# Keys and values of the context in two 64-row halves at once, with two PSUM banks a step

## The chip, the cores and the metric

The kernel runs on one core of a Trainium2 chip. The metric is device time in microseconds of one execution. PE is the matrix engine, ACT, DVE and POOL are the three engines that compute on rows, and SP issues nearly all DMAs.

## The reference

Sixteen batch elements of 256 tokens (128 wide) pass through two layers. With H = 16 heads of 8 and a context of 1601 rows of 64 per batch element:

```python
x = x + tanh(g_xattn[0]) * xattn0(layernorm(x), ctx)   # causal self-attention + attention over ctx, then Wp, bp
x = x + tanh(g_ffn[0])   * ffn0(layernorm(x))          # two quantised linear layers
x = x + tanh(g_xattn[1]) * xattn1(layernorm(x), ctx)   # attention over ctx, then Wo, bo
x = x + tanh(g_ffn[1])   * experts(layernorm(x))       # eight experts, top two
# in each attention over ctx:
k = ctx @ Wk + bk        # 1601 x 64 by 64 x 128
v = ctx @ Wv + bv
y = softmax(q k^T / sqrt(8)) v      # per head
```

## The kernel before

The work is a software pipeline over batch elements. One **turn** has two phases: phase 0 attends for layer 0 of one batch element (60 slots), phase 1 for layer 1 of the one before (52 slots). A **slot** is one tile of 128 context keys (or of tokens, for the self-attention) for a group of four heads. `TIMETABLE` fixes by hand, for every slot, what else is done in it, and each engine runs its part of the slots strictly in that order:

- PE: `score` of this slot (four matmuls, two per PSUM bank, heads in pairs on array rows 0 to 63 and 64 to 127, L1358), one step of row maxima for a later attention (`maximum`, L1326), `values` of the slot before (L1379), then the slot's names from `BESIDE` (`beside`), then a second step of maxima, if there is one. A slot without names is called a bare slot below.
- ACT: two exponentials of 128x512 (L945, out of the two score banks), `take_values` (yt<-PV, L934) when a group of heads is done, then the names' evacuations.
- DVE: the maxima (L1072) and most of the dense layers' work. POOL: the subtractions that split keys in two parts (`split_keys`, L781), masks. SP: `send_keys` writes `kpart` to DRAM and `send_quad` brings it back into KX (L632, L645), each as one instruction stream in the order of the slots.

ACT's PSUM banks are a ring of three (`ACT_RING`), numbered in the order of `ring_items`: two items per slot for the scores, one for each name that ACT evacuates. `fill_act` makes PE wait until the item three before has been evacuated; `score` asks for both banks before its first matmul.

The names that concern the context, for layer l: `ctxTl.0`, `ctxTl.1` turn the context (transposes into PSUM, ACT copies into `ctxT`, 65 partitions: 64 rows and one of ones that carries the biases). `keyl.0` to `keyl.3` are 512, 512, 512 and 65 key columns; `vall.0` to `vall.3` are 4, 4, 4 and 1 value tiles. Each is one ring item and is computed with `by_columns`, that is with four weight loads of 32 columns each, on four column strips of the array. In float32 every matmul shows as two passes. ACT evacuates a key item by two copies (L905, L906) and a value item by one (L883). The planner `maximum_steps` spreads the maxima over the slots by the vector work (`vector_load`) of the names; `moved_places` gives other slots to the names in the first and last turns.

In steady turns the names stand in these slots: layer 1 in phase 0, val1.0 in 13, key1.0 (with Y0.0) in 15, val1.2 (with Y0.1) in 16, val1.1 in 19, key1.1 (with nT0.3) in 20, val1.3 in 21, key1.2 (with nT0.4) in 22, key1.3 in 24; layer 0 in phase 1, key0.0 (with nT1.1, proj0) in 5, key0.1 in 8, key0.2 in 13, key0.3 and val0.0 in 19, val0.1 in 23, val0.2 and val0.3 in 25.

## Time and profile before

| | us |
|---|---|
| median of 3 runs (range) | 3417.24 (3413.12 to 3419.51) |
| the profiled execution | 3412.89 |
| its span | 3411.2 |
| PE, DVE, ACT, POOL busy | 3146.0, 2754.0, 2539.5, 486.4 |

The span is what lies between the first and the last instruction of the program; 1.7 us of the profiled execution lie around it. The ends of PE's instructions are modelled, and its matmuls are pipelined, so that a busy PE is not a PE at its peak: the starts in a timeline say more than the busy time. Idle time of an engine is put down to what ended it.

### The profile page before, as it was taken

What the parts mean: (1) busy time and instruction counts of PE and PEld (TensorE: products, weight loads), DVE (VectorE), ACT (ScalarE), POOL (GpSimd) and SP (SyncE); (2) the same over time, 40 slices, a digit from 0 to 9 for tenths busy, and PEclk for the clock granted to TensorE, in tenths of its full rate; (3) what the DMA queues carried; (4) which work ended last, traced back from release to release, by engine and by line L of the source; (5) the groups of instructions that cost most, each with busy time, mean ns of one, the idle gap of its engine ahead of it and who ended that gap; (6) DMA issues with size and microseconds to landing.
All of it is one profiled execution on the core that took longest, in us unless ns stands there. A gap on an engine that the chain in (4) does not pass through costs nothing.

```text
span 3411.2 us, 113602 instructions
## 1 busy us (share of the span) xinstructions
PE 3146.0 (92%) x46796; PEld 1727.2 (51%) x46796; DVE 2754.0 (81%) x4687; ACT 2539.5 (74%) x5345; POOL 486.4 (14%) x980
## 2 busy tenths in 40 slices
PE   3888999999999999999999999999999999999887
PEld 1444455555545555555555545455554555545444
DVE  4667888888888888888888888888888888888784
ACT  1666877778787777877777777777878778787765
POOL 2111111111111111111111011111111111111100
PEclk9999999999999999999999999999999999999999
DMA  6313434314243332424323243422424333242210
GB/s 168 106 40 92 121 89 114 95 51 117 82 112 98 99 86 57 123 83 123 90 75 89 82 121 90 114 85 53 117 79 123 89 91 79 81 117 83 86 24 5
DMA packets 126580, 309.55 MB, mean 91 GB/s; under 512 B 18116, under 2 KB 76152, under 8 KB 126072
## 3 DMA queue, kind: packets, MB, share of 16 engines
q1 hardware_dynamic: 126072, 302.29, 31.7%
q8 instruction: 379, 6.21, 0.8%
q14 instruction: 129, 1.06, 0.1%
HBM read 160.08 MB, written 142.15 MB: 89 GB/s over the span
## 4 chain that ended last, share of the span: by engine, by line
PE 63%; ACT 14%; DMA 8%; DVE 8%; issue 6%; POOL 1%; SPq 0%; DVEq 0%; ACTq 0%; POOLq 0%
PE PV L1379 19%; PE ST L1358 16%; PE MX L1326 11%; ACT probs L945 9%; PE ST L1307 7%; PE MX L1307 6%; DMA key_rows<-kpart 5%; DVE mx L1072 4%; DMA KX<-key_rows 3%; ACT wide_a L991 1%; PE MX L1338 1%; PE MX L1332 1%; DVE wide_b L1190 1%; POOL probs L813 1%; ACT kpart L905 1%
## 5 line engine op out<-in xcount | busy, mean ns | idle before, releaser
L945 ACT ACTIVATE probs<-ST 128x512 f32<-128x512 f32 (+2 forms) x3584 | 1916.6, 587 | 595.9 <-PE ST L1358 589.4
L1072 DVE TENSOR_REDUCE mx<-MX 128x2 f32<-128x804 f32 x2048 | 1957.6, 991 | 311.6 <-PE MX L1326 289.8
L1379 PE MATMUL PV<-probs,VX 128*9 128x256 f32 x13312 | 1037.1, 383 | 1.6 <-issue 0.7
L1358 PE MATMUL ST<-QX,KX 64*128 64x256 f32 (+1 forms) x6656 | 799.3, 314 | 112.0 <-ACT probs L945 73.7
L1326 PE MATMUL MX<-KX,QX 62*128 62x402 f32 x4096 | 842.0, 399 | 63.8 <-DMA KX<-key_rows 26.0
L1358 PEld LDWEIGHTS ST<-QX,KX 64*128 64x128 f32 (+1 forms) x6656 | 538.8, 182 | 529.2 <-ACT probs L945 431.6
L1326 PEld LDWEIGHTS MX<-KX,QX 62*128 62x128 f32 x4096 | 405.4, 186 | 362.7 <-issue 147.5
L1379 PEld LDWEIGHTS PV<-probs,VX 128*9 128x9 f32 x13312 | 197.8, 88 | 312.3 <-issue 227.8
L800 POOL CAST npart<-nm 128x8 fp32r<-128x8 f32 x192 | 37.3, 194 | 1153.1 <-DVE nm L1087 874.8
L781 POOL TENSOR_TENSOR kpart<-kpart 128x512 f32<-128x512 f32 (+1 forms) x128 | 132.9, 1038 | 298.2 <-ACT kpart L906 298.1
L813 POOL TENSOR_SCALAR_AFFINE_SELECT probs<-probs 128x512 f32<-128x512 f32 x128 | 81.4, 636 | 647.0 <-ACT probs L945 646.9
L991 ACT ACTIVATE wide_a<-ST,bias_gu 128x256 f32<-128x256 f32 x256 | 107.3, 470 | 85.3 <-PE ST L1307 52.4
L1307 PE MATMUL MX<-down,wide_b 128*32 128x128 f32 x4096 | 139.0, 274 | 10.1 <-DVE wide_b L1190 8.5
L1076 DVE TENSOR_REDUCE mx<-MX 128x4 f32<-128x512 f32 x128 | 88.3, 690 | 61.8 <-PE MX L1338 61.8
L1204 DVE SCALAR_TENSOR_TENSOR acc<-MX,wts,acc 128x128 f32<-128x128 f32 x224 | 68.2, 346 | 83.8 <-PE MX L1307 83.8
L1307 PE MATMUL MX<-xnT,up 128*32 128x256 f32 x2048 | 135.1, 381 | 0.0
L1307 PE MATMUL ST<-xnT,gate 128*32 128x256 f32 x2048 | 135.1, 381 | 0.0
L1307 PEld LDWEIGHTS MX<-down,wide_b 128*32 128x32 f32 x4096 | 113.4, 110 | 39.1 <-DVE wide_b L1190 20.7
L1190 DVE SCALAR_TENSOR_TENSOR wide_b<-MX,bias_gu,wide_a 128x256 f32<-128x256 f32 x256 | 112.1, 480 | 13.4 <-PE MX L1307 9.0
L1307 PE MATMUL ST<-ctxT,wck 65*32 65x512 f32 (+1 forms) x1024 | 115.6, 513 | 1.9 <-ACT ctxT L899 1.7
L1307 PE MATMUL ST<-wcv,ctxT 65*32 65x128 f32 (+1 forms) x3264 | 114.9, 278 | 0.4 <-issue 0.3
L1307 PEld LDWEIGHTS ST<-wcv,ctxT 65*32 65x32 f32 (+1 forms) x3264 | 94.1, 111 | 17.1 <-ACT kpart L906 3.1
(181 smaller groups left out, 2608.7 us busy)
## 6 DMA issues: line engine op xcount, KB each, us to landing
key_rows<-kpart SPq DMA_DIRECT2D x64, 1601.0 KB, 8.5
KX<-key_rows SPq DMA_DIRECT2D x256, 400.2 KB, 5.5
query_rows<-qpart SPq DMA_DIRECT2D x128, 256.0 KB, 2.3
QX<-query_rows SPq DMA_DIRECT2D x64, 256.0 KB, 4.7
ctx<-in_ctx SPq DMA_DIRECT2D x32, 384.0 KB
QS<-query_rows SPq DMA_DIRECT2D x32, 256.0 KB, 6.7
KS<-query_rows SPq DMA_DIRECT2D x32, 256.0 KB, 8.1
max_rows<-nT SPq DMA_DIRECT2D x384, 4.0 KB
```

The lines of the kernel that those rows point to most:

```text
L781: g.tensor_tensor(kpart[1][:, s], kpart[1][:, s], kpart[0][:, s], ALU.subtract).then_inc(kparts_ready, 1)
L813: g.affine_select(out=v, in_=v, pattern=[[0, HQ], [1, P]], compare_op=ALU.is_ge, fill=0.0, base=0, channel_multiplier=-1).then_inc(masked, 1)
L945: a.activation(probs[0:rows, slot % P_RING, half * cols:(half + 1) * cols], act_bank(t, unit)[0:rows, 0:cols], ACT.Exp).then_inc(act_free, 1)
L991: last = a.activation(gb[:, f, :], act_bank(t, name)[:, f * T:(f + 1) * T], ACT.Identity, bias=bias_gu[:, n:n + 1])
L1072: v.reduce_max(mx[:, k, first:first + QT * 4 + 1:QT * 4], banks[:, :, 0:MXW[n % 4]], AX_X).then_inc(dve_free, 1)
L1076: v.reduce_max(out, banks[:, :, 0:PARTS * P].rearrange("p b (r n) -> p b r n", r=PARTS), AX_X).then_inc(dve_free, 1)
L1190: s = v.scalar_tensor_tensor(out=hh[:, f, :], in0=dve_bank(t, name)[:, f * T:(f + 1) * T], scalar=bias_gu[:, n:n + 1], in1=tg[:, f, :], op ...
L1204: s = v.scalar_tensor_tensor(out=acc[:, q, :], in0=dve_bank(t, name)[:, q * C:(q + 1) * C], scalar=wts[:, q, e:e + 1], in1=src[:, q, :], o ...
L1307: last = t_.matmul(out[at:end, :], lhsT[:, at:end], rhs, start=start, stop=stop)
L1326: last = t_.matmul(banks[:, j * CHUNK:j * CHUNK + keys], max_operand(side, h, slice(q * P, (q + 1) * P)), max_operand(KX, h, slice(at, at ...
L1358: last = t_.matmul(banks[half][0:n, pair * (T - lo):(pair + 1) * (T - lo)], score_operand(keys, h, slice(tile * P, tile * P + n)), score_o ...
L1379: last = t_.matmul(PV[32 * j:32 * j + D + 1, lo:T], vals[0:n, tile, h, :], probs[0:n, k % P_RING, at * (T - lo):(at + 1) * (T - lo)], star ...
```

## The change

`ctxT` becomes 128 partitions: the 64 rows of the even key tiles (and of the tail of 65 keys, now tile 6 of 13) on partitions 0 to 63, those of the odd tiles on 64 to 127; the key weights and value weights are loaded twice, once for each half. A key or value step now does both halves: two matmuls (or two rows of tiles) with 64 rows of contraction each, into a bank of the ring each. There are two key steps (512 and 512 columns; 321 and 256) and two value steps (4 and 4 tiles; 3 and 2) per layer instead of four and four. They are plain matmuls of 128 weight columns instead of `by_columns`. On PE and ACT they stand after everything else of their slot, PE's second maximum included; in the ring they take the two numbers after the other names. The turned context is evacuated by one copy of 128 partitions instead of two of 64. The key bias is added by ACT in the evacuation (`activation` with a bias column), the value bias is multiplied with the output weights in the setup and added to the output bias: two operations of DVE, two matmuls, two more of DVE, with waits between. The setup loads four bias columns instead of four bias rows, and the four weight matrices once more. `BESIDE`, the planner's loads (`MORE_LOAD`), the turning of two maxima (`TURN_AFTER`) and the places in the first and last turns (`SHIFTED`, by one to four slots) are altered too.

```diff
-CHUNKS = [(c * CHUNK, min(CHUNK, NK - c * CHUNK)) for c in range(4)]
+TAIL_AT = FULL // 2
+ODD_AT = TAIL_AT * P + TAIL
+HALF_COLUMNS = (ODD_AT, NK - ODD_AT)
+CHUNKS = [[(0, CHUNK), (0, CHUNK)], [(CHUNK, HALF_COLUMNS[0] - CHUNK), (CHUNK, HALF_COLUMNS[1] - CHUNK)]]
+VALUE_TILES = [[(0, 4), (TAIL_AT + 1, TAIL_AT + 5)], [(4, TAIL_AT + 1), (TAIL_AT + 5, KT)]]
...
-    0: ["ctxT1.0", "ln2a", "Y1.3"], 1: ["ln2b"], 2: ["yT1"], 3: ["ctxT1.1"], 4: ["proj1"], 5: ["ln3a"], 6: ["xb1"],
-    8: ["xT1", "ln3b"], 10: ["xT2"], 12: ["qc1"], 13: ["val1.0", "router"], 14: ["route1"], 15: ["key1.0", "Y0.0"],
-    16: ["Y0.1", "val1.2"], 19: ["route2", "val1.1"], 20: ["route3", "key1.1"], 21: ["val1.3"], 22: ["key1.2"],
-    24: ["key1.3"], 28: ["gate0"], 29: ["up0"], 30: ["gate1"], 31: ["prT", "down0", "Y0.2"], 33: ["up1", "gate2"],
-    34: ["down1"], 35: ["Y0.3"], 39: ["up2"], 41: ["gate3"], 42: ["down2", "up3"], 43: ["gate4", "down3"],
-    44: ["Y0.4"], 45: ["up4"], 47: ["down4", "Y0.5"], 49: ["gate5"], 50: ["up5"], 51: ["gate6"], 52: ["down5"],
-    54: ["up6"], 56: ["gate7", "down6"], 57: ["up7"], 58: ["down7"], 59: ["downb", "Y0.6"]}, {
+    0: ["ctxT1.0", "ln2a", "Y1.3"], 2: ["yT1"], 3: ["ctxT1.1", "ln2b"], 4: ["proj1"], 5: ["ln3a"], 6: ["xb1"],
+    8: ["ln3b"], 10: ["xT2", "xT1"], 12: ["qc1"], 13: ["val1.0", "router"], 14: ["route1"], 15: ["key1.0", "Y0.0"],
+    18: ["Y0.1"], 19: ["route2", "val1.1", "route3"], 20: ["key1.1"], 28: ["gate0"], 29: ["up0", "prT"],
+    30: ["gate1"], 31: ["down0", "Y0.2"], 32: ["up1"], 33: ["gate2"], 34: ["down1"], 35: ["Y0.3"], 39: ["up2"],
+    41: ["gate3"], 42: ["down2", "up3"], 43: ["gate4", "down3"], 44: ["Y0.4"], 45: ["up4"], 47: ["gate5"],
+    48: ["down4", "Y0.5"], 50: ["up5"], 51: ["gate6"], 52: ["down5"], 55: ["up6"], 56: ["gate7", "down6"],
+    57: ["up7"], 58: ["down7"], 59: ["downb", "Y0.6"]}, {
     0: ["ctxT0.0", "ln0a", "Y0.7"], 2: ["ln0b"], 3: ["yT0", "ctxT0.1"], 4: ["xb0"], 5: ["proj0", "key0.0"],
-    7: ["ln1a"], 8: ["key0.1"], 10: ["xT0", "ln1b", "rms0"], 11: ["qc0"], 12: ["q0"], 13: ["quant0", "key0.2"],
-    14: ["Y1.0", "k0"], 15: ["quant1"], 16: ["a1T"], 19: ["hid.0", "key0.3", "val0.0", "v0"], 21: ["hid.1"],
-    22: ["sq"], 23: ["val0.1"], 25: ["val0.3", "ssq", "val0.2"], 26: ["rms1"], 27: ["Y1.1"], 28: ["quant2"],
-    29: ["quant3", "quant4"], 31: ["quant5"], 33: ["quant6"], 35: ["a2T.0"], 38: ["a2T.1"], 42: ["ffn"], 47: ["Y1.2"]}]
+    7: ["ln1a"], 8: ["key0.1"], 10: ["xT0", "ln1b", "rms0"], 11: ["qc0"], 12: ["q0"], 13: ["quant0"],
+    14: ["Y1.0", "k0"], 15: ["quant1"], 16: ["a1T"], 18: ["hid.0"], 19: ["v0"], 21: ["hid.1"], 22: ["sq", "val0.0"],
+    25: ["ssq", "val0.1"], 26: ["rms1"], 27: ["Y1.1"], 28: ["quant2"], 29: ["quant3", "quant4"], 31: ["quant5"],
+    32: ["quant6"], 34: ["a2T.0"], 35: ["a2T.1"], 44: ["ffn"], 51: ["Y1.2"]}]
...
+MORE_LOAD = {
+    (0, 0): -0.5, (0, 2): -1.0, (0, 23): 0.5, (0, 26): 0.5, (0, 29): -1.0, (0, 55): 0.5, (1, 1): 0.5, (1, 6): -0.5}
...
         for t, phase, name in s.names:
-            if in_bank(name):
...
             dve[t.i, (phase, job.layer, job.number, step)] = len(dve)
+        for t, phase, name in s.names:
+            if in_halves(name):
+                for half in range(HALVES):
+                    act[t.i, (name, half)] = len(act)
     return act, dve
...
             (wq1[:, :], w["L1_xattn_Wq"]), (wo1[:, :], w["L1_xattn_Wo"]),
-            (wck[0][0:CC, :], w["L0_xattn_Wck"]), (wck[0][CC:CC + 1, :], w["L0_xattn_bck"].unsqueeze(0)),
-            (wcv[0][0:CC, :], w["L0_xattn_Wcv"]), (wcv[0][CC:CC + 1, :], w["L0_xattn_bcv"].unsqueeze(0)),
-            (wck[1][0:CC, :], w["L1_xattn_Wk"]), (wck[1][CC:CC + 1, :], w["L1_xattn_bk"].unsqueeze(0)),
...
+            (wcv[1][0:CC, :], w["L1_xattn_Wv"]), (wcv[1][CC:P, :], w["L1_xattn_Wv"]),
+            (bias_key[:, 0:1], w["L0_xattn_bck"].unsqueeze(1)), (bias_key[:, 1:2], w["L1_xattn_bk"].unsqueeze(1)),
+            (bias_val[:, 0:1], w["L0_xattn_bcv"].unsqueeze(1)), (bias_val[:, 1:2], w["L1_xattn_bv"].unsqueeze(1)),
...
 
-                at, n = CHUNKS[c]
-                s = slice(at, at + n)
-                hold(act_free, t.act(f"key{layer}.{c}"))
-                g.tensor_tensor(kpart[1][:, s], kpart[1][:, s], kpart[0][:, s], ALU.subtract).then_inc(kparts_ready, 1)
-
-                hold(kparts_ready, t.before(1 - layer, layer, len(CHUNKS), len(CHUNKS), c + 1 + BASE))
+                for half in range(HALVES):
+                    at, n = CHUNKS[c][half]
+                    s = slice(half * ODD_AT + at, half * ODD_AT + at + n)
+                    hold(act_free, t.act((f"key{layer}.{c}", half)))
+                    g.tensor_tensor(kpart[1][:, s], kpart[1][:, s], kpart[0][:, s], ALU.subtract).then_inc(kparts_ready, 1)
+
...
+            def turn_context(t, layer, c):
+                name = f"ctxT{layer}.{c}"
+                filled(t, name)
+                MS = act_bank(t, name)
+                at, n = ((0, CHUNK), (CHUNK, TAIL_AT * P - CHUNK))[c]
+                if c:
+                    a.copy(ctxT[0:CC, TAIL_AT * P:ODD_AT], MS[0:CC, n:n + TAIL])
+                a.copy(ctxT[:, at:at + n], MS[:, 0:n]).then_inc(act_free, 1)
+
             def context(t, what, layer, c):
-                name = f"{what}{layer}.{c}"
-                at, n = CHUNKS[c]
                 phase = 1 - layer
-                MS = act_bank(t, name)
-                if what == "ctxT":
-
-                    filled(t, name)
-                    pairs_in = 4 if c == 0 else FULL // 2 - 4
-                    first, n = 4 * 2 * P * c, pairs_in * P
-                    dst = ctxT[0:CC, first:first + 2 * n].rearrange("c (k o p) -> c k o p", o=2, p=P)
-                    if c:
-                        a.copy(ctxT[0:CC, FULL * P:NK], MS[0:CC, n:n + TAIL])
-                    for odd in range(2):
-                        last = a.copy(dst[:, :, odd, :], MS[odd * CC:(odd + 1) * CC, 0:n].rearrange("c (k p) -> c k p", p=P))
-                    last.then_inc(act_free, 1)
-                elif what == "key":
-                    filled(t, name)
-                    if c == 0:
-                        act.wait_ge(key_out, t.before(phase, layer, COPIES, COPIES, BASE))
-                    a.copy(kpart[1][:, at:at + n], MS[:, 0:n])
-                    a.copy(rounded(kpart[0][:, at:at + n]), MS[:, 0:n]).then_inc(act_free, 1)
-                else:
-                    t0, rows = 4 * c, (P if c < 3 else TAIL)
-                    t1 = min(t0 + 4, KT)
-                    turned(t, name, VX[t.side(phase, layer)][0:rows, t0:t1, :, 0:D],
-                           lambda bank: bank[0:rows, 0:(t1 - t0) * C].rearrange("p (t h d) -> p t h d", h=H, d=D))
+                if what == "key" and c == 0:
+                    act.wait_ge(key_out, t.before(phase, layer, COPIES, COPIES, BASE))
+                for half in range(HALVES):
+                    item = (f"{what}{layer}.{c}", half)
+                    filled(t, item)
+                    MS = act_bank(t, item)
+                    if what == "key":
+                        at, n = CHUNKS[c][half]
+                        s, v = slice(half * ODD_AT + at, half * ODD_AT + at + n), bias_key[:, layer:layer + 1]
+                        a.activation(kpart[1][:, s], MS[:, 0:n], ACT.Identity, bias=v)
+                        a.activation(rounded(kpart[0][:, s]), MS[:, 0:n], ACT.Identity, bias=v).then_inc(act_free, 1)
+                    else:
+                        t0, t1 = VALUE_TILES[c][half]
+                        turned(t, item, VX[t.side(phase, layer)][:, t0:t1, :, 0:D],
...
+            for layer in range(2):
+                s = v.tensor_scalar(val_rows[:, layer, :], ctxT[:, 2 * C:3 * C], bias_val[:, layer:layer + 1], None, ALU.add)
+            s.then_inc(dve_set, 1)
+            dve.wait_ge(pe_set, PE_SET + 1)
+            for layer in range(2):
+                s = v.tensor_tensor(bp[layer][:, :], bp[layer][:, :], MX[0][:, layer * C:(layer + 1) * C], ALU.add)
+            s.then_inc(dve_set, 1)
...
+            for layer, weight in enumerate((wp0, wo1)):
+                m = t_.matmul(MX[0][:, layer * C:(layer + 1) * C], val_rows[:, layer, :], weight[:, :], start=True, stop=True)
+            m.then_inc(pe_set, 1)
+            pe.wait_ge(dve_set, DVE_SET + 2)
 
             filled = {"act": 0, "dve": 0}
...
+            def turn_context(t, layer, c):
+                MS = fill_act(t, f"ctxT{layer}.{c}")
+                if c == 0:
+                    pe.wait_ge(ctx_in, t.before(1 - layer, layer, 32, 32, 32 + BASE))
+                for n, k in enumerate(range(4 * c, min(4 * c + 4, TAIL_AT))):
+                    last = t_.transpose(MS[:, n * P:(n + 1) * P], ctx[:, 2 * k * CC:(2 * k + 2) * CC], ident[:, :])
+                if c:
+                    last = t_.transpose(MS[0:CC, (n + 1) * P:(n + 1) * P + TAIL], ctx[0:TAIL, FULL * CC:KT * CC],
+                                        ident[0:TAIL, 0:TAIL])
+                last.then_inc(act_full, 1)
+
             def context(t, what, layer, c):
-                tiles = range(4 * c, min(4 * c + 4, KT))
-                at, n = CHUNKS[c]
-                MS = fill_act(t, f"{what}{layer}.{c}")
-                if what != "ctxT":
-                    pe.wait_ge(act_free, t.act(f"ctxT{layer}.1"))
+
+                banks = [fill_act(t, (f"{what}{layer}.{c}", half)) for half in range(HALVES)]
+                pe.wait_ge(act_free, t.act(f"ctxT{layer}.1"))
+                halves = [slice(CC * half, CC * (half + 1)) for half in range(HALVES)]
                 if what == "key":
-                    by_columns(MS[:, 0:n], wck[layer][:, :], ctxT[:, at:at + n], start=True, stop=True).then_inc(act_full, 1)
+                    for half, rows in enumerate(halves):
+                        at, n = CHUNKS[c][half]
+                        t_.matmul(banks[half][:, 0:n], wck[layer][rows, :], ctxT[rows, at:at + n], start=True,
+                                  stop=True).then_inc(act_full, 1)
                     return
-                if what == "ctxT":
-                    if c == 0:
-                        pe.wait_ge(ctx_in, t.before(1 - layer, layer, 32, 32, 32 + BASE))
-                    for n, k in enumerate(range(4 * c, min(4 * c + 4, FULL // 2))):
-                        last = t_.transpose(MS[:, n * P:(n + 1) * P], ctx[:, 2 * k * CC:(2 * k + 2) * CC], ident[:, :])
-                    if c:
-                        last = t_.transpose(MS[0:CC, (n + 1) * P:(n + 1) * P + TAIL], ctx[0:TAIL, FULL * CC:KT * CC],
-                                            ident[0:TAIL, 0:TAIL])
-                    last.then_inc(act_full, 1)
-                    return
-                for k in tiles:
-                    n = P if k < FULL else TAIL
-                    last = by_columns(MS[0:n, (k % 4) * C:(k % 4 + 1) * C], ctxT[:, k * P:k * P + n], wcv[layer][:, :],
+                tiles = [range(*VALUE_TILES[c][half]) for half in range(HALVES)]
+                order = [(half, n) for n in range(len(tiles[0])) for half in range(HALVES) if n < len(tiles[half]) - half]
+                for half, n in [*order, (1, len(tiles[1]) - 1)]:
+                    at = (tiles[half][n] - half * (TAIL_AT + 1)) * P
+                    last = t_.matmul(banks[half][:, n * C:(n + 1) * C], ctxT[halves[half], at:at + P], wcv[layer][halves[half], :],
                                      start=True, stop=True)
...
                     beside(*entry)
                 for step in s.steps[EARLY:]:
                     maximum(*step)
+                for t, phase, name in s.names:
+                    if in_halves(name):
+                        context(t, name[0:3], int(name[3]), int(name[5]))
 
 
 _INS = ["x", "ctx_512", "g_xattn", "g_ffn",
```

## Rows read from the trace of the kernel before

**Rows 1.** Page, part 1: busy us of each engine (share of the span)

```profile
PE 3146.0 (92%) x46796; PEld 1727.2 (51%) x46796; DVE 2754.0 (81%) x4687; ACT 2539.5 (74%) x5345; POOL 486.4 (14%) x980
```

**Rows 2.** The waits of the whole span: engine, line, releaser: us, times, longest

```profile
ACT probs L945 <- PE ST L1358: 589.4, 1280, 9.0
PEld ST L1358 <- ACT probs L945: 433.9, 888, 1.4
...
PE MX L1326 <- DMA KX<-key_rows: 26.0, 15, 14.2
```

**Rows 3.** One line's instructions (L998, once a turn), window 600 to 3100 us

```profile
L998 ACT ACTIVATE wide_b<-wide_a x12: 1059/1060/1061, 775.4 to 3009.2; 128x1024 f32<-128x1024 f32 x12
```

**Rows 4.** Timeline of ACT: start us, us, instruction, [idle before <-releaser]

```profile
1355.75 1.08 ACT L945 ACTIVATE probs<-ST 128x512 f32<-128x512 f32 x2 [0.22 <-PE ST L1358]
1357.05 1.08 ACT L945 ACTIVATE probs<-ST 128x512 f32<-128x512 f32 x2 [0.22 <-PE ST L1358]
1358.66 0.59 ACT L905 COPY kpart<-ST 128x512 f32<-128x512 f32 x1 [0.52 <-PE ST L1307]
...
1359.62 1.11 ACT L945 ACTIVATE probs<-ST 128x512 f32<-128x512 f32 x2
```

**Rows 5.** Timeline of PE in the same stretch

```profile
1356.49 0.50 PE L1358 MATMUL ST<-QX,KX 64*128 64x256 f32 x4
...
1357.11 0.62 PE L1379 MATMUL PV<-probs,VX 128*9 128x256 f32 x8
1357.55 1.04 PE L1307 MATMUL ST<-ctxT,wck 65*32 65x512 f32 x8
```

**Rows 6.** Timeline of ACT, a slot with a value step

```profile
1384.48 1.08 ACT L945 ACTIVATE probs<-ST 128x512 f32<-128x512 f32 x2
1385.85 0.59 ACT L883 COPY VX<-ST 128x512 f32<-128x512 f32 x1 [0.29 <-PE ST L1307]
1386.33 0.60 ACT L945 ACTIVATE probs<-ST 128x512 f32<-128x512 f32 x1
```

**Rows 7.** Timeline of ACT, a slot with one turned maximum

```profile
1375.36 1.08 ACT L945 ACTIVATE probs<-ST 128x512 f32<-128x512 f32 x2 [0.22 <-PE ST L1358]
...
1377.15 0.60 ACT L945 ACTIVATE probs<-ST 128x512 f32<-128x512 f32 x1 [0.57 <-PE ST L1358]
```

**Rows 8.** Timeline of ACT, a slot with two ring items

```profile
1348.74 0.37 ACT L883 COPY yT<-ST 128x256 f32<-128x256 f32 x1
```

**Rows 9.** Timeline of PE in the same slot

```profile
1349.26 0.50 PE L1358 MATMUL ST<-QX,KX 64*128 64x256 f32 x4
```

**Rows 10.** Timeline of ACT, a slot with key1.0 and Y0.0

```profile
1253.71 0.38 ACT L934 COPY yt<-PV 128x256 f32<-128x256 f32 x1
1254.28 0.58 ACT L905 COPY kpart<-ST 128x512 f32<-128x512 f32 x1 [0.19 <-PE ST L1307]
```

**Rows 11.** Timeline of PE in the same slot

```profile
1254.03 0.31 PE L1307 MATMUL MX<-pick_y,yt 128*32 128x36 f32 x16
```

**Rows 12.** Lines by shape: busy us, mean ns | idle before

```profile
L919 ACT ACTIVATE qpart<-ST,bias_col 128x256 f32<-128x256 f32 x64 | 30.7, 479 | 4.2 <-PE ST L1307 1.3
...
L883 ACT COPY xnT<-ST 128x256 f32<-128x256 f32 x48 | 17.9, 373 | 5.0 <-PE ST L1448 5.0
...
L1499 PE MATMUL MX<-down_b,wide_b 8*128 8x128 f32 x64 | 11.3, 296 | 0.0
```

**Rows 13.** Timeline of ACT, a slot with up1 and gate2

```profile
1289.23 0.84 ACT L991 ACTIVATE wide_a<-ST,bias_gu 128x256 f32<-128x256 f32 x2 [1.34 <-DVE wide_b L1190]
```

**Rows 14.** Timeline of ACT, a slot with gate3

```profile
1303.63 0.84 ACT L991 ACTIVATE wide_a<-ST,bias_gu 128x256 f32<-128x256 f32 x2 [0.52 <-PE ST L1307]
```

**Rows 15.** Timeline of SP (its DMA queue)

```profile
1376.60 0.63 SPq L678 DMA_DIRECT2D max_rows<-nT  x2
1378.95 0.90 SPq L632 DMA_DIRECT2D key_rows<-kpart  x2
```

**Rows 16.** Timeline of SP, one load of the start

```profile
8.97 0.44 SPq L598 DMA_DIRECT2D wcv<-in_L_xattn_bcv  x1
```

More of the change, by code:

```diff
@@ L139, in maximum_steps @@
                   for slot in range(before + 1, deadline + 1)]
-        loads = [vector_load(*place) for place in places]
+        loads = [vector_load(*place) + MORE_LOAD.get(place, 0.0) for place in places]
         level = 0.0
@@ L197, in moved_places @@
     move((16, 0), (16, 1), experts)
+    for turn, shifts in SHIFTED.items():
+        for name, by in shifts.items():
+            to = moved[turn][name]
+            moved[turn][name] = (*to[:2], max(0, to[2] + by))
     return moved
@@ L279, in in_bank, with in_halves @@
         or name == "router"
+def in_halves(name):
+    return name[0:3] in ("val", "key") and name[0:4] != "keys"
 def for_act(name):
@@ L351, in ring_items @@
         for t, phase, name in s.names:
-            if in_bank(name):
+            if in_bank(name) and not in_halves(name):
                 ring = act if for_act(name) else dve
@@ L588, in flamingo_gated_blocks @@
         SENT = 16 * 2
+        PIECES = len(CHUNKS) * HALVES
         COPIES = 16 * 2
@@ L938, in exponentials @@
                 tile = slot - job.tile0
-                rows = TAIL if job.cross and tile == FULL else P
+                rows = tile_rows(tile) if job.cross else P
                 cols = HQ // HALVES * (T if job.cross or tile == 0 else P)
@@ L1415, in context @@
                                      start=True, stop=True)
-                last.then_inc(act_full, 1)
+                    if n == len(tiles[half]) - 1:
+                        last.then_inc(act_full, 1)
             def beside(t, phase, name):
-                if not in_bank(name):
+                if not in_bank(name) or in_halves(name):
                     return
                 if name[0:4] == "ctxT":
-                    context(t, "ctxT", int(name[4]), int(name[6]))
-                    return
@@ L1424, in beside @@
-                if name[0:3] in ("key", "val"):
-                    context(t, name[0:3], int(name[3]), int(name[5]))
+                    turn_context(t, int(name[4]), int(name[6]))
                     return
@@ L1532, in _ @@
                     maximum(*step)
+                for t, phase, name in s.names:
+                    if in_halves(name):
+                        context(t, name[0:3], int(name[3]), int(name[5]))
 _INS = ["x", "ctx_512", "g_xattn", "g_ffn",
```

50 lines of the change are left out of this document (33 added, 17 removed), and 9 rows, old and new, of tables (SHIFTED, moved).

## The prediction

> **What bounds the kernel now.** I read the page first: PE is busy 92% of the span, and DVE (81%) and ACT (74%) stand well behind [rows 1]. That alone would make PE's work the bound. The waits say otherwise: ACT's exponentials wait for the score matmuls for 589 us, and PE's score weights wait for the exponentials for 434 us, 888 times [rows 2]. The two wait for each other. One line that runs once a turn gives the length of a turn: (3009.2 - 775.4) / 11 = 203.1 us for 112 slots [rows 3].
>
> The timelines show the loop. In a bare slot the first exponential starts at 1355.75, the next slot's at 1357.05: 1.30 us [rows 4]. An exponential lasts 0.60 us (the pair 1.08), so the first ends at 1356.35; the next scores start at 1356.49, 0.14 later, and the next exponential 0.56 after that [rows 4, 5]. With three banks, scores can't start before the slot's first exponential has emptied its bank. One more item in the ring makes them wait for the second: a slot with a small evacuation lasts 1377.15 - 1375.36 = 1.79 us, 0.49 more [rows 7]. Two more items make them wait for the first of these items: yT's copy ends at 1348.74 + 0.37 = 1349.11, and the scores start at 1349.26, again 0.15 later [rows 8, 9]. This rule, 0.15 us from the evacuation that frees the bank to the scores and 0.56 to the exponential, is what I apply below.
>
> A key step costs its slot 1359.62 - 1357.05 = 2.57 us, 1.26 over a bare one [rows 4]. It is made of PE's two passes (from 1357.55 on, 1.04 us to their modelled end), 0.52 of ACT idle for them, and two copies in 0.96 [rows 4, 5]. PE has by then gone on to the next scores, so that ACT goes from the copies to exponentials without a gap. A value step costs 1386.33 - 1384.48 = 1.85, 0.55 over a bare slot [rows 6].
>
> **The change, step by step.** The steps of the steady turn first, each against a bare slot of 1.31.
>
> *First key step, 512 and 512 columns.* PE's two passes of both halves run beside each other as the score pairs of the two row halves do, so they take what one chunk took: 1.04 us from their start. They start a little later, since the array changes from column strips to row halves ahead of them: no row has that for these shapes; from 0 to 0.2, I take 0.1. ACT's first evacuation starts at 1358.66 + 0.1 = 1358.76. A bias column makes an ACT operation longer: 479 ns against 373 ns for a copy of the same 128x256 [rows 12]; per operation 0 (if it hides behind the next) to 0.11 us, and I take 0.10. Four operations of 0.48 + 0.10 are 2.32 us, and the next exponential starts at 1361.08. The first half is empty when its second operation ends, 1358.76 + 0.58 + 0.69 = 1360.03, and the scores behind it would allow the exponential at + 0.15 + 0.56 = 1360.74, sooner, so ACT decides. Slot 4.03, so 2.72 over bare, for which the kernel before pays two key steps, 2.52. **+0.2.**
>
> *Second key step, 321 and 256 columns.* Passes shorter by 0.16 each, but the slot's second maximum now stands ahead on PE (about 0.3). Evacuation from 1358.74; two operations on 321 columns 0.92; 1359.66 + 0.71 = 1360.37. Slot 3.32, 2.0 over bare, against a key step and a tail item, 1.26 + 0.49 = 1.75. **+0.25.**
>
> *First value step, 4 and 4 tiles.* Each pass now needs 128 weight columns for 128 moving ones. The nearest row is L1499: the form has two passes a matmul and 296 ns each [rows 12]; hidden loads give the old stream time, exposed ones up to 0.3 more, and I take 0.1 for start and loads. Evacuation at 1385.85 + 0.1 = 1385.95, first half empty at 1386.54, then 0.71: 1387.25. Here PE, waiting for the bank, decides, as in [rows 8, 9]. Slot 2.77, 1.46 over bare, against 2 x 0.55 = 1.10. **+0.35.** *Second value step, 3 and 2 tiles:* 0.2 less on PE, 0.1 less for the copy: 1.15 against 0.55 + 0.49. **+0.1.**
>
> That is +0.9 a layer, +1.8 a turn. *One place costs more.* Key1.0 shares its slot with Y0.0. Before, its matmuls ran while ACT worked on exponentials and yt (yt to 1253.71 + 0.38 = 1254.09), and Y0.0's matmuls came behind them on PE, at 1254.03 [rows 10, 11]. Now the key step is queued behind Y0.0 on PE, and Y0.0 waits for yt: the key matmuls start about 1.2 later, and ACT's evacuation starts at about 1255.5 instead of 1254.28 [rows 10]. What is queued behind it on ACT is the next slot's exponentials, and PE's values of the next slot wait for these: **+1.1** (0.9 to 1.5). Three old key steps stood beside a turned maximum, whose 0.49 they shared; the two new ones that do need a second bank and wait for the second exponential: +0.3 (0 to 1.0). Sum of the steps: +3.2 a turn.
>
> *What goes.* The turned context needs one copy less, twice a layer; at most 0.48 + 0.28 a layer where ACT decides, 0 where the scores behind it do: I take 0.6 a turn. KX's DMA is waited for 15 times, 26.0 us in total, of which 14.2 is one wait at the start [rows 2]: 0.85 a turn. SP was free at about 1377.3 and sent key_rows at 1378.95, when POOL had split the last key piece [rows 15]; with layer 0's keys done in slot 8, SP sends them up to 1.6 us sooner, and the maxima are then the next that is ready: -0.85. POOL still splits four pieces and has 14% to do. Up1 and gate2 part: ACT idled 1.34 before that gate and 0.52 before gate3 [rows 13, 14]; -0.6 (0 to -0.8). xT1 beside xT2: -0.2. The other moves of names, planner loads and turned maxima add or take no item of the ring; I take 0, between -1.5 and +1. Sum: -2.25. The DVE's work is unchanged, and it has 19% of idle time as cover; if that weren't enough, the longer context slots, in which it gets only two maxima, would cost up to 1 us a turn.
>
> Net: 3.2 - 2.25 = +0.95 a turn, and 16 turns give +15. *Start:* four more loads of 0.44 us of SP's queue [rows 16], all waited for, 1.8; two DVE operations, two matmuls and two more DVE operations in a row, with the waits between, about 1.5 (1 to 2.5). Earlier places in the first and last turns: 0, from -6 to +2. **3412.9 + 15 + 3.3 = 3431.** The profiled execution is the low one of the runs shown, 4.3 under the median; for a median I say **3434**.
>
> The Trainium skill, "TensorEngine Tiling (Array Packing)", section Theoretical Speedup, gives up to 2x for contractions of 64 rows or fewer, and its section PSUM Bottleneck warns that "Tiling speeds up TensorE but not PSUM evacuation". By the first alone the time would be that of rival A; by the second the two ACT operations per key bank stay, and they are the 0.96 us of rows 4 that my sum keeps. The trace sides with the second: ACT idles 0.52 us of a key slot's extra 1.26 [rows 4].
>
> **The rivals.**
>
> *A, PE is the bound (faster).* A key chunk's two passes are 0.43 us apart, so before a layer streams 3 x 0.86 + 0.22 for keys and 13 x 0.21 for values, 5.5 us; afterwards 1.4 + 1.5 = 2.9. Over 32 layers that saves 85 us, and if all of it counts the time is 3413 - 85 + 3 = 3331; if a third counts, 3388. For it: 92% busy [rows 1]. Against it: PE's idle time for the bank in a slot that has nothing else [rows 2]. Chance 0.08 for the third or more.
>
> *B, the new places win (faster).* The steps cost what I say or a bit less (bias hidden behind the next operation, -0.6 a turn; the second bank rarely waited for), and the other moves bring -1.5 a turn: 3.2 - 0.6 - 0.7 - 2.25 - 1.5 = -1.85, so 3413 - 30 + 3 = 3386; half of that 3400. For it: DVE and PE idle times in crowded slots as in rows 13. Chance 0.2.
>
> *C, nothing measurable.* The two sums cancel to within 0.2%, 3410 to 3424 for a median of 3417. 0.14.
>
> *D, the halves don't run side by side (slower still).* If a float32 matmul's two passes of one half ran before the other's, each step's PE time doubles: 0.85 + 0.54 + 0.86 + 0.66 = 2.9 us a layer, 93 us: 3525. Against it: the four column strips of a key chunk take 1.04 us together for two passes each [rows 5], so passes of different strips do overlap. 0.05.
>
> My forecast keeps 0.53. What a measurement of this kernel can tell from no change is about 0.2%. Faster: A and the 0.18 of B that ends beyond 0.2%, 0.26; the same: C and the rest of B, 0.16; slower: the forecast and D, 0.58. The forecast's own range is 3415 to 3470; the asked-for one takes in most of B: 3388 to 3475.
>
> **What would show it.** In a first key slot: four kpart operations of 0.48 to 0.58 us start to start, exponentials right behind, slot near 4.0 us. In a value step: PE's scores start 0.15 us after the first VX copy ends, with a wait of PE for VX or kpart in the list that isn't there now. The slot of key1.0 near 5 us. No wait for KX's DMA after the start. PE's busy share falls while the turn (line L998's successor) grows from 203.1 to about 204. Wrong would be: scores that start before the first half is evacuated, key slots under 3.6 us, or a turn shorter than 202.5.

## The result, and the profile after

The changed kernel takes 3459.0 us (3455.7 to 3462.4, four runs) against 3416.9 (3413.1 to 3419.5, four runs beside it): ratio 1.0124, interval 1.0107 to 1.0142, 42 us slower. I had said slower by 17. The profiled execution took 3462.4 us with a span of 3460.6, 49.4 over the span before.

Page of the changed kernel, parts 1 and 5:

```profile
PE 3086.1 (89%) x43600; PEld 1692.7 (49%) x43600; DVE 2747.7 (79%) x4691; ACT 2542.5 (73%) x5281; POOL 484.7 (14%) x980
...
L994 ACT ACTIVATE probs<-ST 128x512 f32<-128x512 f32 (+2 forms) x3584 | 1915.8, 586 | 627.5 <-PE ST L1420 624.9
...
L1420 PE MATMUL ST<-QX,KX 64*128 64x256 f32 (+1 forms) x6656 | 801.9, 315 | 209.0 <-ACT kpart L956 80.6
```

A line reads: what ran, times run | busy us, mean ns of one | us the engine was idle before it, and for whom it waited. PE has 60 us less to do than in [rows 1] and is busy 89% instead of 92%. ACT's work is the same within 3 us. What grew are waits, in both directions. The waits of the whole span (us, times, longest):

```profile
PEld ST L1420 <- ACT kpart L956: 122.0, 62, 2.5
...
PE ST L1420 <- ACT VX L933: 50.5, 62, 0.9
...
PE MX L1388 <- DMA KX<-key_rows: 16.6, 1, 16.6
```

The scores now wait for the evacuation of a key or value half, 62 times each (weight loads and matmuls are listed apart). The DMA wait of [rows 2] is down from 15 times to the one at the start. The line that runs once a turn, as in [rows 3]:

```profile
L1045 ACT ACTIVATE wide_b<-wide_a x12: 1058/1059/1059, 796.5 to 3053.0; 128x1024 f32<-128x1024 f32 x12
```

(3053.0 - 796.5) / 11 = 205.1 us, 2.1 over [rows 3]. Below, slot lengths are the distance between the first exponentials of two slots, as a mean over turns 3 to 13; the sum over a turn's 112 slots is 203.1 before and 205.4 after. The granted clock of TensorE over these turns is 1.00 in both kernels, to two places: the lower of its two levels holds for 20 of the changed kernel's 2260 us and for 10 before. My estimate from that is at most 0.5 us a turn ((20 - 10) / 2 / 11).

Timeline of ACT, layer 1's first value step and first key step of one turn (start us, us, instruction, [idle before]):

```profile
1277.36 1.08 ACT L994 ACTIVATE probs<-ST 128x512 f32<-128x512 f32 x2
...
1279.53 1.08 ACT L933 COPY VX<-ST 128x512 f32<-128x512 f32 x2 [0.82 <-PE ST L1481]
1280.76 0.66 ACT L994 ACTIVATE probs<-ST 128x256 f32<-128x256 f32 x2 [0.16 <-PE ST L1420]
...
1282.01 1.08 ACT L994 ACTIVATE probs<-ST 128x512 f32<-128x512 f32 x2 [0.49 <-PE ST L1420]
1282.98 0.38 ACT L983 COPY yt<-PV 128x256 f32<-128x256 f32 x1
1283.90 0.69 ACT L955 ACTIVATE kpart<-ST,bias_key 128x512 f32<-128x512 f32 x1 [0.54 <-PE ST L1474]
...
1285.62 0.70 ACT L956 ACTIVATE kpart<-ST,bias_key 128x512 fp32r<-128x512 f32 x1
1286.19 1.10 ACT L994 ACTIVATE probs<-ST 128x512 f32<-128x512 f32 x2
```

PE in the same stretch:

```profile
1277.30 0.62 PE L1441 MATMUL PV<-probs,VX 128*9 128x256 f32 x8
1278.04 0.31 PE L1369 MATMUL MX<-rwT,xnT 128*32 128x8 f32 x16
1278.28 1.16 PE L1481 MATMUL ST<-wcv,ctxT 64*128 64x128 f32 x16
1280.26 0.44 PE L1420 MATMUL ST<-QS,KS 64*128 64x128 f32 x4 [0.82 <-ACT VX L933]
...
1282.40 0.33 PE L1369 MATMUL MX<-pick_y,yt 128*32 128x36 f32 x16
1282.71 1.13 PE L1474 MATMUL ST<-ctxT,wck 64*128 64x512 f32 x4
1285.31 0.50 PE L1420 MATMUL ST<-QX,KX 64*128 64x256 f32 x4 [1.47 <-ACT kpart L956]
```

Read the value step: PE starts it behind the router's matmuls, 0.92 us into the slot; its first evacuation starts 2.17 into the slot, after 0.82 of idle ACT; then PE is the one that idles, 0.82, and its scores start 0.14 after the first half is out (one such copy takes 0.59; 1279.53 + 0.59 = 1280.12). The slot lasts 3.40. Before, the value step of [rows 6] was followed by exponentials 0.48 after its evacuation began. In the key slot the four operations start 0.57 to 0.58 apart and the exponentials come right behind them: 4.18. By slots, in us:

| slot, and what stands in it | before | forecast | after |
|---|---|---|---|
| layer 1: 13, first value step, router | 2.00 | 2.77 | 3.40 |
| 15, first key step, Y0.0 | 2.48 | 5.1 | 4.18 |
| 19, second value step, routing | 1.89 | 2.46 | 2.88 |
| 20, second key step, turned maximum | 2.75 | 3.6 | 4.01 |
| layer 0: 5, first key step, turned maximum, proj0 | 3.21 | 4.3 | 4.76 |
| 8, second key step | 2.56 | 3.32 | 3.43 |
| 22, first value step, a square | 1.92 | 2.77 | 3.48 |
| 25, second value step (before: two), squares | 3.10 | - | 3.38 |

The forecast column adds the terms of my working to a slot with nothing else in it (for the two slots with a turned maximum, the whole 0.3 to each). Seven slots lost a step or two and give back 0.5 to 1.0 each. Outside the context's slots, 30 and 31 of layer 0 fell by 1.3 together (the DMA wait), up1 and gate2 (32 and 33 of layer 1) by 0.74, the context's transposes by 0.44.

### The profile page after: what moved, and what is told of

It is laid out like the page before. It is cut to its first block, busy times and chain, and to the rows that moved or that the text cites. A ratio compares the mean times of both kernels' runs of the same rounds, so it can differ in the third digit from the quotient of the medians.

```text
span 3460.6 us, 107096 instructions
## 1 busy us (share of the span) xinstructions
PE 3086.1 (89%) x43600; PEld 1692.7 (49%) x43600; DVE 2747.7 (79%) x4691; ACT 2542.5 (73%) x5281; POOL 484.7 (14%) x980
## 3 DMA queue, kind: packets, MB, share of 16 engines
q14 instruction: 128, 1.05, 0.1%
## 4 chain that ended last, share of the span: by engine, by line
PE 72%; ACT 11%; DVE 9%; issue 5%; DMA 1%; SPq 1%; POOL 1%; ACTq 0%; POOLq 0%; DVEq 0%
PE PV L1441 21%; PE ST L1420 19%; PE MX L1388 13%; PE MX L1369 7%; DVE mx L1129 6%; ACT probs L994 6%; PE ST L1369 4%; PE ST L1474 2%; PE ST L1481 2%; PE MX L1400 1%; ACT kpart L955 1%; PE MX L1394 1%; ACT kpart L956 1%; ACT VX L933 1%; ACT wide_a L1038 1%
## 5 line engine op out<-in xcount | busy, mean ns | idle before, releaser
L1441 PE MATMUL PV<-probs,VX 128*9 128x256 f32 (+1 forms) x13312 | 1044.6, 385 | 3.0 <-issue 2.4
L1441 PEld LDWEIGHTS PV<-probs,VX 128*9 128x9 f32 (+1 forms) x13312 | 197.9, 88 | 317.8 <-issue 231.7
L831 POOL TENSOR_TENSOR kpart<-kpart 128x512 f32<-128x512 f32 (+2 forms) x128 | 130.9, 1044 | 94.0 <-ACT kpart L956 93.9
L955 ACT ACTIVATE kpart<-ST,bias_key 128x512 f32<-128x512 f32 (+2 forms) x128 | 76.4, 597 | 53.4 <-PE ST L1474 53.4
L1242 DVE SCALAR_TENSOR_TENSOR wide_a<-wide_a 128x512 f32<-128x512 f32 x128 | 93.3, 729 | 0.0
L1369 PEld LDWEIGHTS ST<-xnT,gate 128*32 128x32 f32 x2048 | 67.3, 111 | 43.5 <-issue 0.9
```

Source lines behind the costliest of these rows:

```text
L831: g.tensor_tensor(kpart[1][:, s], kpart[1][:, s], kpart[0][:, s], ALU.subtract).then_inc(kparts_ready, 1)
L955: a.activation(kpart[1][:, s], MS[:, 0:n], ACT.Identity, bias=v)
L1242: link(v.scalar_tensor_tensor(out=tg, in0=tg, scalar=1.0, in1=gb, op0=ALU.add, op1=ALU.mult))
L1369: last = t_.matmul(out[at:end, :], lhsT[:, at:end], rhs, start=start, stop=stop)
L1441: last = t_.matmul(PV[32 * j:32 * j + D + 1, lo:T], vals[0:n, tile, h, :], probs[0:n, k % P_RING, at * (T - lo):(at + 1) * (T - lo)], star ...
```

## The experiments

Every result below is a ratio to the kernel before on the same chip, with its interval; differences in us are ratios times 3417. The changed kernel, at +42, is the start of most.

**The key bias.** `a.activation(kpart.., bias=v)` becomes `a.copy(kpart..)`.

> The changed kernel, but the four evacuations of a key step are copies without the bias column (the bias of the keys is left out of what is computed). Bias theory: an operation is 0.10 us shorter, 16 of them a turn, all on the path in the key slots: the turn is 1.6 us shorter than after's 205.5, and the time 3459 - 26 = 3433. Bank theory (the context's matmuls start late, since their second bank waits for the slot's own first exponential): the same 0.10 per operation holds where ACT decides, but nothing of the rest goes; at most 3433, and value slots (19 and 22/25) stay exactly as long. If the bias operations hide behind their successors: 3459.

Measured 3429.3, 1.0044 (1.0029 to 1.0059): 27 us less than the changed kernel, the bias theory's number. One line by shape in the changed kernel, then in this one:

```profile
L955 ACT ACTIVATE kpart<-ST,bias_key 128x512 f32<-128x512 f32 x64 | 44.1, 689 | 29.8 <-PE ST L1474 29.8
```

```profile
L955 ACT COPY kpart<-ST 128x512 f32<-128x512 f32 x64 | 38.2, 596 | 29.4 <-PE ST L1474 29.4
```

689 - 596 = 93 ns an operation, and the turn is 203.75 instead of 205.42. This term of my sum was right. It was also avoidable: the key bias adds the same number, the query times the bias, to every score of a query and head, and the softmax over these scores cancels it. The attention that is computed without it is the same; a value bias does not cancel.

**One half, then the other.** Loops swapped: `for half: MS = fill_act(half); its matmuls`, instead of both banks first.

> The changed kernel, but PE takes the first half's bank and runs the first half's matmuls before it asks for the second bank. Bank theory: the first half starts about 0.4 us (0.9 with a turned maximum in the slot) sooner than in after, ACT's first evacuation comes by as much sooner, and a turn loses about 8 x 0.3 = 2.4 us: 3459 - 38 = 3421. Rival (side-by-side streaming is what the change gives, and it is needed): one half alone takes PE as long as both together, so the second half ends 0.5 us (keys) to 0.8 us (values) later; if that decides, a turn grows by 2 to 4 us: 3490 to 3520. If PE's start does not matter, 3459.

Measured 3451.1, 1.0107 (1.0090 to 1.0124): 6 us less, and the intervals overlap. Only slots 19 (2.88 to 2.62) and 8 (3.43 to 3.28) fall. As the only cause, the bank theory falls. Side by side brings slot 13 nothing either: its sixteen passes now take 1.71 us instead of 1.16, and it lasts 3.41 instead of 3.40. The next run shows what else stands ahead.

**Ahead of the second maximum.** On PE `context(...)` moves ahead of `for step in s.steps[EARLY:]: maximum(*step)`.

> The changed kernel, but PE runs the key and value steps ahead of the slot's second maximum, as the kernel before did. Queue theory: what made the steps dearer than I worked out is in part that they are queued behind a maximum, which waits for its DVE bank: the second turn's slots 19 and 20 fall from 8.0 and 6.0 us to about 4 and 4.5 (-5), and the steady turn by 0.5 to 1 us: 3459 - 5 - 12 = 3442. Bank theory: the start is set by the bank of the first exponential, which comes at about the time the second maximum is done, so the steady turn stays within 0.3 us: 3454. Rival: the maxima now come later and DVE, which is busy 79%, starves: slower, 3465.

Measured 3446.4, 1.0098 (1.0083 to 1.0113): 9 us less, the intervals again just overlapping. The first two turns take 318.9 us instead of 326.1, and a steady turn 204.9. In the second turn of the changed kernel slots 19 and 20 took 8.0 and 6.0 us. PE there:

```profile
262.04 0.70 PE L1388 MATMUL MX<-KX,QX 62*128 62x402 f32 x2 [2.93 <-DVE ys L1160]
...
263.64 0.70 PE L1388 MATMUL MX<-KX,QX 62*128 62x402 f32 x2
264.14 1.48 PE L1481 MATMUL ST<-wcv,ctxT 64*128 64x128 f32 x10
```

DVE has waited 1.70 us for POOL's `rms` and then run quant2, so Y0's evacuation (`ys`) comes late; the maximum waits for that bank, the value step waits behind two maxima, and ACT's next exponentials behind that. The clock adds to it: from 261.0 to 271.2, after this idle time of PE began, the granted clock is 0.50, the lower level, and the two passes of a maximum take 0.70 us where they took 0.45 at 258.42.

**The old places.** `BESIDE` of everything but the context's names as before; `MORE_LOAD`, `SHIFTED`, `TURN_AFTER` empty.

> The changed kernel with everything that is not a key, value or context-transpose step back in the slots of the kernel before (experts, xT, a2T, routing, the extra planner loads, the shifts of the first and last turns, the later turned maxima). If the moves bring what I summed, 0.8 us a turn without the KX wait (which the early end of the keys removes, and which stays removed here): 3459 + 13 = 3472. If the moves bring nothing: 3459. If they are what costs (first two turns +10 us by the shifts): 3445.

Measured 3511.6, 1.0279 (1.0262 to 1.0296): 53 us more, beyond all three theories. The turn is 208.6. Of its 3.2 us, 1.7 are slot 21 (3.00 against 1.31), 0.5 slots 24 and 25, 0.6 the experts' slots 29 to 33, 0.4 slot 10 of layer 0. Slot 21 itself is two things. ACT there in one turn, then in another:

```profile
1314.01 1.08 ACT L972 ACTIVATE probs<-ST 65x512 f32<-65x512 f32 x2
1317.49 1.08 ACT L972 ACTIVATE probs<-ST 128x512 f32<-128x512 f32 x2 [2.40 <-PE ST L1398]
```

```profile
2355.54 1.08 ACT L972 ACTIVATE probs<-ST 65x512 f32<-65x512 f32 x2
2357.49 1.08 ACT L972 ACTIVATE probs<-ST 128x512 f32<-128x512 f32 x2 [0.88 <-PE ST L1398]
```

PE runs both of the self-attention's maxima in this slot, ahead of the next scores (in the changed kernel they stand in slot 20); that makes 1.95, in three turns of eleven. In the other eight it lasts 3.2 to 3.5, with a granted clock of 0.51 from 1313.8 to 1317.2 in the turn shown: PE had been idle three times just before, 0.71, 0.49 and 1.13 us. The mean of 3.00 is thus 0.6 by the place of the maxima and 1.05 by the clock, some 17 of the 53 us.

**Half by half in the old eight slots.** Same 64-row halves, one bank a step, e.g. `MS = fill_act(t, f"key{layer}.{2*c+half}")`.

> The changed kernel (its other moves kept, without the shifts of the first and last turns), but a key or value step takes one half and one bank: eight steps of 64 rows a layer-half each, in the slots that the eight steps of the kernel before had. Theory of the ring (two items in a slot make PE's scores wait for the first of them, and ACT for those scores; that, with the later start, is what a step of two banks costs): a turn falls from 205.4 to about before's 203.1 minus the moves' 1 to 2, plus 1.6 for the bias: 202.5 to 203.5, and the time 3405 to 3425. Rival (contractions of 64 rows cost PE's time, each matmul with 128 weight columns and no strips): the value steps are 0.1 to 0.3 us longer each than before's, 3430 to 3450. If the two banks cost nothing and the bias and the moves are all: 3459.

**The kernel before with the other places.** Keys, values and transposes untouched.

> The kernel before, keys and values and the turned context as they are and where they are, with the changed kernel's other places (experts, xT, a2T, prT, routing, planner loads, turned maxima). By the comparison of the changed kernel with its old places (53 us, 3.2 us a turn) the moves would bring up to 3.2 a turn here too: 3414 - 51 = 3363. Rival: some 2 us of the 3.2 are places where the new context steps collided with the old ones (slots 21 to 25), so here only xT, experts and a2T count, about 1.0 a turn: 3398. If the moves bring something only beside the new steps: 3414.

**Without the shifts.** `SHIFTED = {}` in the changed kernel.

> The changed kernel without the shifts of the names of the first turns and of the last one. The trace puts 7 us more than before into the first two turns. If the shifts bring nothing or cost: 3452 to 3459. If they bring what the places of before lacked (the comparison with the old places has 10 us in the first two turns and 6 in the last ones): 3459 + 10 = 3469.

Measured: one bank a step 3441.0, 1.0068 (1.0050 to 1.0086); before with the places 3404.0, 0.9964 (0.9952 to 0.9976); no shifts 3468.4, 1.0145 (1.0115 to 1.0175), which the changed kernel's interval doesn't tell apart. All three are without shifts, so they make a ledger: the places -12 us; from there to 64-row halves in single steps (bias, fold, weight loads, one transpose copy less) +36; from there to two banks at once, last in the slot, +26 (with some 12 either way, by the intervals); together +50, the no-shifts kernel. The last term is more than the two banks: the single steps of this run also stand ahead of the second maximum. ACT in a value slot of the one-bank kernel:

```profile
1272.96 1.08 ACT L972 ACTIVATE probs<-ST 128x512 f32<-128x512 f32 x2 [0.24 <-PE ST L1397]
1274.61 0.59 ACT L910 COPY VX<-ST 128x512 f32<-128x512 f32 x1 [0.56 <-PE ST L1455]
1275.09 1.09 ACT L972 ACTIVATE probs<-ST 128x512 f32<-128x512 f32 x2
```

One item leaves a bank for the next scores, so exponentials come 0.48 after the copy began, as in [rows 6]. The places bring 3.2 us a turn beside the new steps but 0.6 beside the old ones (203.06 to 202.43): most of their value was to make room for the new steps, and a third of it was the clock in slot 21.

**The last key step of layer 0 in slot 17,** otherwise as the run with the places.

> As the kernel before with the other moves (e6), and the last key step of layer 0 two slots sooner (17 instead of 19). If the wait for KX's DMA (1.2 us a turn in slot 30) comes from the last key piece being split late, it goes, and the time is e6's less 18 us. Rival: the wait comes from the DMA's own time behind SP's queue: e6's time, with the wait still there.

Measured 3393.9, 0.9931 (0.9914 to 0.9949): 11 us less again, with the turn down by 0.92. The waits of the kernel before with the places, and of this one:

```profile
PE MX L1319 <- DMA KX<-key_rows: 28.7, 14, 17.4
```

```profile
PE MX L1319 <- DMA KX<-key_rows: 17.2, 1, 17.2
```

The wait came from the late split of the last key piece. No run below is faster beyond the intervals. A variant without the extra planner loads and with Y0.1 of the second turn moved back took 3398.3, 0.9950 (0.9936 to 0.9965), no better:

> As e9 (the kernel before with the other places and the last key step of layer 0 two slots sooner), without the extra planner loads and with Y0.1 of the second turn back in slot 16. The second turn's slots 18 to 20 took 5 us more than before's in e9; if the loads and Y0.1 made that, 3394 - 5 = 3389; if the extra loads help the steady turn (0.2 us each in a slot or two), 3394 to 3400.

**Without the fold of the value biases.** The six operations and their waits are gone, and the value biases are missing from the output.

> The changed kernel without the fold of the value biases (the two DVE additions into val_rows, two matmuls, two DVE additions; the value biases are left out of what is computed). The changed kernel's first exponential starts 3.1 us after before's (100.9 against 97.8), of which I put 1.5 to the fold and 1.8 to four loads. If so, it starts 1.5 us sooner (99.4) and the time is 3457; if the fold lies beside other setup work, nothing moves: 100.9 and 3459. The turns stay at 205.4 under every theory.

The first exponential of the changed kernel, then of this one:

```profile
100.95 1.08 ACT L994 ACTIVATE probs<-ST 128x512 f32<-128x512 f32 x2 [8.05 <-PE ST L1420]
```

```profile
98.11 1.08 ACT L994 ACTIVATE probs<-ST 128x512 f32<-128x512 f32 x2 [8.06 <-PE ST L1408]
```

The fold costs 2.8 us of the start and the loads only 0.3 (98.1 against 97.8 before), to within a microsecond: in the twelve profiles with the changed kernel's setup the first exponential starts between 99.7 and 102.2. The whole, 3457.9, 1.0130 (1.0114 to 1.0147), is not told apart from the changed kernel: a shift of 3 us at the start can be lost at the ends.

**Y0.0 in slot 17.** `15: ["key1.0"], 17: ["Y0.0"]`.

> The changed kernel with Y0.0 in slot 17 instead of 15, where key1.0 stands behind it on PE. The step 'key1.0 queued behind Y0.0, which waits for yt: +1.1 us a turn' says: slot 15 falls from 4.18 to about 3.1 and a turn by about 0.9 with slot 17's gain of some tenths off: 3459 - 14 = 3445. The reading of the trace after (Y0.0's matmuls run before the slot's yt, in 0.3 us of PE, ahead of the second bank's release): slot 15 stays within 0.1 of 4.18, 3455 to 3463.

Measured 3465.2, 1.0147 (1.0130 to 1.0164), not told apart from the changed kernel; slot 15 takes 4.20. Y0.0 cost key1.0 nothing.

**Both edits.** Half by half and ahead of the second maximum.

> The changed kernel with both edits: one half after the other, and ahead of the second maximum. Alone they brought 8 us (two banks asked for late) and 13 us (place ahead of the maximum). If each removes its own delay of PE's start (bank of the first exponential; queue), together they bring more than their sum, since each alone leaves the other delay: 3459 - 25 to - 35 = 3430. If they remove the same delay: 3446. If the start is not what costs and scores wait for the first half's evacuation whatever precedes: 3446 as well, with PE idle before the scores still 0.6 to 0.8 us a value slot.

Measured 3432.7, 1.0051 (1.0033 to 1.0070): 25 us less, more than 6 and 9. Each alone leaves the other's delay. A turn is 203.8, no longer than the 204.1 of the one-bank kernel: once a step starts early, two banks in one slot cost nothing over one bank in two slots.

**First in the slot.** PE runs the step ahead of router, Y0.0 and proj0 as well.

> The changed kernel, but PE runs a key or value step right behind the values and a turned maximum, ahead of the slot's other matmuls (router, Y0.0, proj0) and the second maximum. Queue theory: in the value slot with the router the step then starts at the release of the first exponential's bank (0.70 us into the slot) instead of 0.92: that slot 3.40 to 3.2, the key slot with proj0 4.76 to 4.6, with the rest as in the run with the place ahead of the maximum alone (204.9 a turn): 204.5, and 3459 - 12 - 6 = 3441. If the two DVE evacuations now come late and cost their slots: 3450 to 3460.

> The same, and one half after the other, so that nothing but PE's own work stands ahead of the first half. If the late start is what I had left out of the sum, the value slots fall toward the 2.77 and 2.46 us of my working (3.40 to about 3.0, 2.88 to 2.6), the first key slots by 0.2 to 0.3, and a turn from 203.8 (both edits of the run before) to about 203.0: 3433 - 10 = 3423. If the length of the evacuations and passes decides by itself: 3433, the value slots still above 3.2.

> As the run before, and the keys evacuated by copies without the bias column (the key biases are left out of what is computed). The two causes, start and bias, are independent if this is 26 to 29 us under the run before, about 3395; if the bias only filled time that the later start left, the difference is under 15 us.

The third is the second without the key bias. Measured: 3431.3, 1.0038 (1.0023 to 1.0054) with both banks; **3411.8, 0.9983 (0.9974 to 0.9993)** half by half, 48 us under the changed kernel; 3390.3, 0.9918 (0.9903 to 0.9933) without the key bias, which still computes the same attention. That is 28 us under the kernel before and not told apart from the 0.9931 that the places and one key step bring with the old steps. The value slot of the timeline above, in the second of the three, ACT and then PE:

```profile
1457.70 1.09 ACT L994 ACTIVATE probs<-ST 128x512 f32<-128x512 f32 x2
...
1459.44 1.14 ACT L933 COPY VX<-ST 128x512 f32<-128x512 f32 x2 [0.39 <-PE ST L1478]
1460.67 0.66 ACT L994 ACTIVATE probs<-ST 128x256 f32<-128x256 f32 x2
```

```profile
1458.19 1.71 PE L1478 MATMUL ST<-wcv,ctxT 64*128 64x128 f32 x16
1459.83 0.31 PE L1369 MATMUL MX<-rwT,xnT 128*32 128x8 f32 x16
1460.17 0.44 PE L1420 MATMUL ST<-QS,KS 64*128 64x128 f32 x4
```

The matmuls take longer (1.71 instead of 1.16 us) and the slot is shorter (2.98 instead of 3.40): they start 0.49 into the slot instead of 0.92, ACT idles 0.39 instead of 0.82, and the router and the second half fill PE's wait. The other slots: 15 from 4.18 to 4.03, 19 from 2.88 to 2.61, 20 from 4.01 to 3.59, 5 from 4.76 to 4.31, 8 from 3.43 to 3.10, 22 from 3.48 to 3.30; a turn 202.7. The square of slot 22 is why it falls by only 0.2. ACT there, in the same run:

```profile
1187.84 1.06 ACT L1045 ACTIVATE wide_b<-wide_a 128x1024 f32<-128x1024 f32 x1
1188.84 1.14 ACT L933 COPY VX<-ST 128x512 f32<-128x512 f32 x2
```

The evacuation comes right behind the square; PE's earlier start gives nothing more there. The bias is worth 22 us here, 27 in the changed kernel, between the two cases I had set (26 to 29, under 15). The intervals don't tell 22 from 27, and the four key slots give back 1.15 us a turn here and 1.31 there, so most of it is apart from the late start.

## Why the prediction was right in sign and wrong in size

*Right.* The two-bank rule: scores start 0.14 after the first half's evacuation. The key operations in a row with 0.1 each for the bias, the second key step (3.32 against 3.43), the transposes (0.6 against 0.44), up1 and gate2 (0.6 against 0.74), the DMA wait (0.85 against some 1.2, and its reason). Rival A (PE's work bounds) is refuted plainly: PE has 60 us less to do and the kernel is 42 us slower. The halves do run side by side, so rival D is out too. Rival B was half right: the places win where the old steps stay.

*Wrong, the step that failed: "They start a little later ... I take 0.1".* I had priced a change of the array there, and left out what stands ahead of the step on PE. The edit puts it last in its slot, behind the router and the second maximum, and has it ask for the bank of the slot's own first exponential. I took the value evacuation 1.47 us into the slot; it comes at 2.17. In the key slot it is 1.71 against 1.89, though there the bias operations decide. The first two runs first in the slot settle this: they alter nothing but PE's order and when it asks for the second bank, and 29 and 48 us go, more than the whole loss. The slots say the same. Against what they lasted before, the eight context slots should have grown by 7.5 us a turn by my working (without the 1.1 of Y0.0 and the 0.3 of the turned maxima). They grew by 9.6, and in the run half by half and first in the slot by 7.4. Two thirds of the excess stand in three slots of layer 1: 13, behind the router (0.48), 19, for the second bank (0.39), and 20, behind the second maximum (0.52). *A smaller term:* the seven slots that lost steps gave back 4.9 us, where I had counted 5.6; of this I had only the 0.3 for the turned maxima that old key steps had shared a slot with.

*Wrong, and hiding part of it:* "+1.1" for key1.0 behind Y0.0. The yt that Y0.0 reads is taken in an earlier slot, not by the copy in slot 15 that I set it behind: Y0.0's matmuls start at 1282.40, that copy at 1282.98. My own rows had it: Y0.0's matmuls start at 1254.03, before the copy ends at 1254.09 [rows 10, 11]. Without this error my sum would have been +2.1 for the steps, where 4.7 is measured (all context slots together: 9.6 - 4.9); with it, +3.2. The gains I put at -2.25, and they are -2.3. Net 2.35 a turn against 0.95: 22 us over 16 turns.

*Other moves, "0, between -1.5 and +1":* right only as a remainder. Beside the new steps they are worth 3.2 a turn, 1.05 of it by the clock; without them and the shifts the change would have cost 95 us.

*Start and ends.* +3.3 for the start, 3.1 measured, but that the sum fits is luck: fold some 2.8 instead of 1.5, loads some 0.3 instead of 1.8. For the ends I took 0. Between the two profiled executions they cost 9 us (49.4 - 3.1 - 16 x 2.35 = 8.7), first of all in the second turn, 9.3 us longer, where the step stands behind two maxima and a late DVE. And 3431 + 4.3 is 3435, not the 3434 I wrote.

The Trainium skill, "ScalarE: Activation LUTs", section "What ACT_TABLE_LOAD costs", gives 93 ns for a pointer operand such as a bias column: the trace has 93 at 512 columns (689 against 596), 102 at 321 (530 against 428), 85 at 256 (478 against 393), so it agrees to within 10 ns. The 0.10 from [rows 12] agreed too.

Still open: which planner load or turning puts both self-attention maxima into slot 21 of the old places, how much of the places' 12 us each move brings, and the price of each single shift in the first and last turns; none was run alone.

## What to carry to other kernels

When work of several short steps is put into one, ask first when the engine can *begin* it: which instructions are queued ahead, and which buffer is the last it asks for. Start as early in the slot as the first buffer allows: here that was worth 48 us, although the two halves then ran less side by side. Having 60 us less to do on PE brought nothing here, where PE and ACT wait for each other over a ring of three banks. Look for work that can be left out before you find it a cheaper place: the key bias, which the softmax cancels, cost 27 us. And test the placement that comes with a change apart from the change: here it was worth 12 us by itself and 24 with one key step more moved, while the rest cost 36 to 62.

## What the runs showed of the hardware that I had not expected

A value step's two halves of 64 rows, four matmuls each, run fully side by side only if the matmuls alternate: sixteen passes of 64 rows, 128 weight and 128 moving columns take 1.16 us alternating and 1.71 half after half. A key step has one matmul of 512 columns a half, issued one behind the other in every run, and its four passes overlap as they are: 1.13 us, where the two passes on column strips took 1.04 [rows 5]. ACT's bias column costs 80 to 102 ns an operation, even in a row of operations whose overlaps hide part of each: the starts are 0.57 apart, where two copies before took 0.96 together [rows 4].
